# Where VectorE takes the dot products of gathered groups 4 to 7 in its order

## The chip, the cores and the metric

One Trainium2 chip, one of its cores. The metric is the device time of one execution in microseconds (us); of several runs the median is given. The engines are TensorE (PE in the profile), its weight loads (PEld), VectorE (DVE), ScalarE (ACT), GpSimd (POOL) and SyncE (SP).

## The reference, cut to what matters

64 sequences of 256 tokens pass a small tower: a two-layer reversible stream with a feed-forward network and hashed attention, a linear-attention block, and a product-key memory. Only the last layer matters here. For each token and each of 8 heads it takes the best 8 of 128 x 128 experts, and gathers two rows of 128 numbers for each:

```
s, idx = top_k(sub_scores, 8)                      # two halves per head
best_s, best_pos = top_k(s[0][:, None] + s[1][None, :], 8)
indices = take_along_axis(all_idx, best_pos)       # 64 expert numbers per token
x = einsum('nd,nhkd->nhk', q_tok, w_down[indices])
vals = gelu(x) * softmax(best_s)
out = einsum('nhk,nhkd->nd', vals, w_up[indices])
```

`q_tok` is the layer-normalised output of the tower (`z`), and the result is added to the tower's output.

## The kernel before

A sequence is one iteration of a loop of 64 (62 of them in a hardware loop, the last two written out). Its 256 tokens are two tiles of 128 partitions. Each tile has 64 expert numbers per token. So an iteration gathers 128 times 128 rows of 256 floats from `table` into `ring`: one indirect DMA of GpSimd (L410) per slot. They come in 8 groups of 16. Groups 0 to 3 are tile 0, groups 4 to 7 tile 1. `ring` has four places, so group g of one iteration reuses the place of the group four before it.

A group passes five stages:

- GpSimd issues its 16 gathers. It waits first for the expert numbers of the tile (`index_ready`, handed over by `hand_over_numbers`, the cast into `x_index` at L1173) and for a free place (`slots_free`).
- VectorE takes 16 dot products (`dots`, L1200) with `x_expert`. Each half of 8 waits for the landing of its half of the gathers.
- ScalarE applies the gelu (`bend`, L802), and VectorE multiplies with the gate (`values`, L1207).
- ScalarE scales the 16 second halves of the rows with those values (`scale_rows`, L807).
- TensorE adds them up in PSUM by identity matmuls (`experts`, L627), and that frees the place. After four groups `finish` (L1212, L1214) takes the sum out to `out_rows`, and SyncE stores it.

The tower of later sequences is interleaved by hand with these groups. In VectorE's `head(it)` the tower of sequence it+1 goes from the hashed attention to the top-k and ends with the handing over of the numbers of tile 0 of it+1. In `tail(it)` come the rest of the groups of `it`, tile 1's numbers of it+1, groups 0 and 1 of it+1, and the first part of the tower of it+2. Every engine runs its instructions in the order in which they are written; between engines there are only semaphores.

The steps of VectorE's head in question are `second_ffn` (L1103, waits for TensorE's second feed-forward matmuls L482), `normalise` of `h` into `xhat` (its last step is L964), `linear_attention` (`kv_diag`, L1108, waits for matmul L595), `linear_attention_out` (`h2` at L1112, waits for matmul L605, then `normalise` into `z`), `finish(0)`, four `top_halves` (L1124 and L1129, wait for matmuls L618), `choose` (ending with L1155 and L1157), `mark(0)` (L1162, L1164), `sum_numbers` (L1168) and the cast L1173. Between `kv_diag` and `h2` stand matmul L602, ScalarE's `boT` (L793) and matmul L605.

TensorE's order in the head is: groups 0, 1 and 2, the second feed-forward, the linear attention, group 3, the transposes of `z` and the top-k scores, then groups 4 and 5. The tail starts with the feed-forward of it+2.

Of the kernel before, what the change touches and what calls it, by code (L numbers as in the profile page):

```python
# [52 lines left out]
GROUP = 16  # L53
# [46 lines left out]
def build(nc, ids, emb, pos, vecs, consts, b2, wqk, wv, wo, rots, w1, w2, wblk, wq, keysT, table, out):  # L100
    batches = ids.shape[1] // TILES
    vocabulary = emb.shape[0]
    with ExitStack() as ctx:
# [594 lines left out]
        def _(act):  # L698
# [34 lines left out]
            def turned(it, n, scale=None, bias=None):  # L733
                act.wait_ge(xT_in_psum.sem, xT_in_psum.at(it, n + 1))
                if scale is None:
                    ins = act.activation(xT[:, :], ps_tr[:, 0:SEQ], ACT.Copy)
                else:
                    ins = act.activation(xT[:, :], ps_tr[:, 0:SEQ], ACT.Identity, bias=vec[:, bias:bias + 1], scale=vec[:, scale:scale + 1])  # L738
                ins.then_inc(xT_ready.sem, 1)
# [29 lines left out]
            def exponentials(it, heads):  # L769
                for n in heads:  # L770
                    act.wait_ge(scores_in_psum.sem, scores_in_psum.at(it, n + 1))
                    act.activation(weights[:, n, :, :].rearrange("p t s -> p (t s)"), ps_pair[n % 2][:, :], ACT.Exp).then_inc(weights_ready.sem, 1)  # L772
# [6 lines left out]
            def second_ffn(it):  # L779
                turned(it, 2, LN2B_S, LN2B_B)  # L780
                feed_forward(it, 1)
# [13 lines left out]
            def softmax(it):  # L795
                act.wait_ge(shifted_ready.sem, shifted_ready.at(it, 1))
                act.activation(exps[:, :, :].rearrange("p h k -> p (h k)"), shifted[:, :, :].rearrange("p h k -> p (h k)"),
                               ACT.Exp).then_inc(exps_ready.sem, 1)

            def bend(g, it):  # L800
                act.wait_ge(dots_ready.sem, dots_ready.at(it, g + 1))
                act.activation(gelu[:, g % 2, :], dot[:, g % 2, :], ACT.Gelu_apprx_tanh).then_inc(gelu_ready.sem, 1)  # L802

            def scale_rows(g, it, rows=range(GROUP)):
                act.wait_ge(value_ready.sem, value_ready.at(it, g + 1))
                for s in rows:
                    ins = act.activation(ring[:, g % RING, s, 1, :], ring[:, g % RING, s, 1, :], ACT.Copy,  # L807
                                         scale=value[:, g % RING, s:s + 1])
                if rows[-1] == GROUP - 1:
                    ins.then_inc(scaled.sem, 1)  # L810

            def head(it, tower=True):

                if tower:
                    exponentials(it + 1, range(EARLY_HEADS, HEADS))
                scale_rows(0, it)
                bend(1, it)
                scale_rows(1, it)
                bend(2, it)
                scale_rows(2, it)  # L820
                if tower:
                    attention_out(it + 1)
                bend(3, it)

                scale_rows(3, it, range(0, 10))
                if tower:
                    second_ffn(it + 1)
                scale_rows(3, it, range(10, GROUP))
                if tower:
                    linear_attention(it + 1)  # L830
                bend(4, it)
                if tower:
                    linear_attention_out(it + 1)
                    turned(it + 1, 4)
                bend(5, it)
                scale_rows(4, it)
                scale_rows(5, it)
                if tower:
                    softmax(it + 1)

            def tail(it, tower=True, groups=True, next_one=True):

# [49 lines left out]
        def _(dve):  # L892
# [299 lines left out]
            def dots(g, it, rows=range(GROUP)):  # L1192

                t = g // (GROUPS // TILES)
                for s in rows:
                    if s % (GROUP // 2) == 0:
                        half = gathered[g][2 * s // GROUP]
                        dve.wait_ge(half.sem, half.at(it, 16 * GROUP // 2))
                    row = ring[:, g % RING, s, 0, :]
                    ins = dve.scalar_tensor_tensor(row, row, 1.0, x_expert[:, t, :], ALU.mult, ALU.mult, accum_out=dot[:, g % 2, s:s + 1])  # L1200
                if rows[-1] == GROUP - 1:
                    ins.then_inc(dots_ready.sem, 1)

            def values(g, it):

                dve.wait_ge(gelu_ready.sem, gelu_ready.at(it, g + 1))
                dve.tensor_tensor(value[:, g % RING, :], gelu[:, g % 2, :], x_gate[:, g, :], ALU.mult).then_inc(value_ready.sem, 1)  # L1207
# [11 lines left out]
            first, second = range(0, GROUP // 2), range(GROUP // 2, GROUP)  # L1219

            def head(it, tower=True):


                if tower:
                    thresholds(it + 1, BITS_2)
                values(1, it)
                if tower:
                    thresholds(it + 1, BITS_3)
                dots(2, it, first)
                if tower:  # L1230
                    chunks(it + 1)

                for n in range(HEADS):
                    if tower:
                        pick(it + 1, n)
                    if n < 4:
                        dots(2, it, second[2 * n:2 * n + 2])
                    elif n == 4:
                        values(2, it)
                if tower:  # L1240
                    dve.drain()
                    attention_mean(it + 1)
                dots(3, it)
                if tower:
                    attention_out(it + 1)
                values(3, it)
                if tower:
                    normalise(it + 1, y1, xhat)
                    half_sums(it + 1)
                dots(4, it)  # L1250
                if tower:
                    second_ffn(it + 1)
                    normalise(it + 1, h, xhat)
                dots(5, it, range(0, 10))
                if tower:
                    linear_attention(it + 1)
                dots(5, it, range(10, GROUP))
                if tower:
                    linear_attention_out(it + 1)
                finish(0, it)  # L1260
                values(4, it)

                for pair in range(HEADS // 2):
                    if tower:
                        top_halves(it + 1, pair)
                    dots(6, it, first[2 * pair:2 * pair + 2])
                    if pair == 0:
                        values(5, it)
                if tower:
                    choose(it + 1)  # L1270
                    mark(0)
                    sum_numbers()
                    hand_over_numbers(0)

            def tail(it, tower=True, groups=True, next_one=True):

                if tower:
                    embed(it + 2)  # L1280
                if groups:
                    dots(6, it, second)
                    dots(7, it, first)
                if next_one:
                    mark(1)
                    gate_sums(it + 1)
                if tower:
                    first_ffn(it + 2)
                if groups:
                    values(6, it)  # L1290
                if next_one:
                    sum_numbers()
                    hand_over(0)
                    hand_over_residual(0)
                    gates(0)
                if tower:
                    heads(it + 2)
                if groups:
                    dots(7, it, second)
                if next_one:  # L1300
                    hand_over_numbers(1)
                    dots(0, it + 1)
                if groups:
                    values(7, it)
                if tower:
                    sides(it + 2)
                if next_one:
                    dve.drain()
                    hand_over(1)
                    gates(1)  # L1310
                if tower:
                    buckets(it + 2, range(TILES))
                if next_one:
                    dots(1, it + 1)
                if tower:
                    thresholds(it + 2, BITS_1)
                if groups:
                    finish(1, it)
                if next_one:
                    hand_over_residual(1)  # L1320
                    values(0, it + 1)
# [90 lines left out]
```

## Time and profile before

| what | value |
|---|---|
| runs | 10809.09, 10838.76, 10836.75 us |
| median of the runs | 10836.75 us |
| profiled execution, its own time | 10818.83 us |
| its span from the first to the last instruction | 10817.0 us |
| TensorE | busy 62% of the span |
| VectorE | busy 77% |
| ScalarE | busy 36% |
| GpSimd | busy 75% |
| mean granted TensorE clock | 0.747 |
| the 16 DMA engines | some 33 to 36% busy |

Busy time of an engine counts its instructions alone. What an engine waits for is told by the view of waits, and the order within one iteration by the timeline. All timeline rows further down are from one iteration in the middle, whose first gather starts at 5000.23 us and whose successor's starts at 5166.85 us.

### The profile page before, as it was taken

How to read it: one execution, taken by the hardware profiler on the slowest of the kernel's cores; microseconds unless marked ns; L12 is line 12 of the kernel's file. 1: busy time of each engine (PE TensorE's matmuls, PEld its weight loads, DVE VectorE, ACT ScalarE, POOL GpSimd, SP SyncE). 2: the span in 40 equal slices, each digit the busy share in tenths (PEclk: the TensorE clock that was granted, in tenths of full speed). 3: DMA queues.
4: the chain of work that ended last, by engine and by line, in shares of the span. 5: the costliest groups of instructions: out<-in, count | busy, mean ns of one | idle time of the engine just before them, and what ended most of it. 6: DMA issues, size and time to landing. Idle time of an engine off the chain costs nothing.

```text
span 10817.0 us, 119189 instructions
## 1 busy us (share of the span) xinstructions
PE 6655.2 (62%) x20045; PEld 3835.0 (35%) x20045; DVE 8313.6 (77%) x41122; ACT 3857.7 (36%) x10956; POOL 8117.7 (75%) x8325
## 2 busy tenths in 40 slices
PE   4566666665666666666666666666566666666663
PEld 3333333333333333333333333333333333333331
DVE  6777787787787777877877778778778777787783
ACT  1333333333333333333333333333333333333332
POOL 6777777777777777777777777777777777777777
PEclk6777777777777777777777777777777777777776
DMA  7333333333333333333333333333333333333333
GB/s 102 102 104 104 104 103 103 104 103 103 103 104 103 103 103 104 103 103 104 103 103 103 104 103 102 103 104 103 103 103 103 103 103 103 104 102 103 103 103 98
DMA packets 431579, 1115.07 MB, mean 103 GB/s; under 512 B 137297, under 2 KB 165458, under 8 KB 430162
## 3 DMA queue, kind: packets, MB, share of 16 engines
q0 software_dynamic: 397312, 1082.66, 36.1%
q1 hardware_dynamic: 31250, 25.97, 0.7%
q14 instruction: 513, 4.20, 0.1%
q10 hardware_dynamic: 2496, 2.10, 0.1%
q8 instruction: 8, 0.13, 0.0%
HBM read 1093.54 MB, written 16.65 MB: 103 GB/s over the span
## 4 chain that ended last, share of the span: by engine, by line
POOL 53%; issue 19%; DVE 18%; PE 7%; DMA 2%; DVEq 1%; ACT 0%; POOLq 0%; ACTq 0%; PEldq 0%
POOL ring L410 52%; DVE half_i L1129 5%; DVE half_s L1124 3%; PE ps_mix L627 2%; DMA ring<-table,x_index 2%; DVE best_p L1155 1%; DVE expert L1168 1%; DVE ring L1200 1%; POOL ring L397 1%; DVE masked_v L1164 1%; DVE best_s L1149 1%; PE ps_pair L602 1%; PE ps_pair L605 1%; PE ps_wide L618 1%; PE ps_wide L508 1%
## 5 line engine op out<-in xcount | busy, mean ns | idle before, releaser
L410 POOL DMA_INDIRECT ring<-table,x_index x8192 | 7988.4, 975 | 2639.7 <-issue 2492.1
L627 PE MATMUL ps_mix<-ring,cst 128*128 128x512 f32 x4096 | 2434.9, 753 | 794.0 <-ACT ring L807 793.9
L807 ACT ACTIVATE ring<-ring,value 128x128 f32<-128x128 f32 x8192 | 2452.5, 388 | 588.2 <-DVE value L1207 588.2
L1200 DVE SCALAR_TENSOR_TENSOR ring<-ring,x_expert 128x128 f32<-128x128 f32 x8192 | 1837.2, 285 | 1066.6 <-DMA ring<-table,x_index 1061.8
L627 PEld LDWEIGHTS ps_mix<-ring,cst 128*128 128x128 f32 x4096 | 985.2, 249 | 2040.6 <-issue 1156.7
L549 PE MATMUL ps_wide<-masked_v,weights 128*128 128x272 f32 x4096 | 1006.3, 400 | 27.6 <-DVE picked L1072 23.5
L469 PE MATMUL ps_tr<-cst,xhat 128*128 128x128 f32 x512 | 147.4, 382 | 1343.4 <-DVE xhat L964 1343.3
L549 PEld LDWEIGHTS ps_wide<-masked_v,weights 128*128 128x128 f32 x4096 | 758.8, 190 | 290.6 <-DVE picked L1072 117.9
L1200 DVE DVE_READ_ACCUMULATOR ring<-ring,x_expert 128x1 f32 x8192 | 653.9, 80 | 0.0
L469 PEld LDWEIGHTS ps_tr<-cst,xhat 128*128 128x128 f32 x512 | 65.4, 177 | 1479.0 <-DVE xhat L964 1470.4
L1076 DVE TENSOR_REDUCE hashed<-picked 128x136 f32<-128x544 f32 x512 | 548.3, 1071 | 46.7
L1042 DVE SCALAR_TENSOR_TENSOR below<-ps_tr,probe 96x256 f32<-96x256 f32 x896 | 376.5, 420 | 260.7 <-issue 199.1
L802 ACT ACTIVATE gelu<-dot 128x16 f32<-128x16 f32 x512 | 107.8, 211 | 1291.5 <-DVE ring L1200 1290.8
L738 ACT ACTIVATE xT<-ps_tr,vec 128x256 f32<-128x256 f32 x192 | 108.3, 564 | 1194.5 <-PE ps_tr L469 1194.5
L1072 DVE TENSOR_TENSOR picked<-ps_wide,own 128x272 f32<-128x272 f32 x1024 | 400.2, 432 | 96.2 <-PE ps_wide L549 96.2
L602 PE MATMUL ps_pair<-bqT,kv_diag 128*128 128x256 f32 x128 | 77.6, 709 | 618.1 <-DVE kv_diag L1108 618.1
L772 ACT ACTIVATE weights<-ps_pair 128x512 f32<-128x512 f32 x512 | 284.6, 595 | 415.0 <-PE ps_pair L520 413.0
L475 PE MATMUL ps_wide<-xT,w_sb 128*128 128x256 f32 x1024 | 370.9, 524 | 83.8 <-ACT xT L738 83.8
L520 PE MATMUL ps_pair<-qT,kT 32*128 32x256 f32 x2048 | 383.7, 422 | 55.6 <-ACT weights L772 55.6
L618 PE MATMUL ps_wide<-key_x,xT 128*128 128x256 f32 x1024 | 342.6, 478 | 0.0
L618 PE MATMUL ps_pair<-key_x,xT 128*128 128x256 f32 x1024 | 329.5, 463 | 0.0
L1062 DVE TENSOR_TENSOR masked_v<-v_one,seen 128x1088 f32<-128x1088 f32 x256 | 319.3, 1307 | 4.8
(202 smaller groups left out, 10401.3 us busy)
## 6 DMA issues: line engine op xcount, KB each, us to landing
ring<-table,x_index POOLq DMA_INDIRECT x8192, 2.9
out<-out_rows SPq DMA_DIRECT2D x128, 64.0 KB, 2.6
emb_rows<-emb_all SPq DMA_DIRECT2D x63, 128.0 KB, 2.6
emb_all<-ring SPq DMA_DIRECT2D x7, 1024.0 KB, 20.6
ring<-emb,ids_col POOLq DMA_INDIRECT x126, 13.1
w_sb<-w ACTq DMA_DIRECT2D x2, 512.0 KB, 4.7
emb_all<-ring SPq DMA_DIRECT2D x1, 896.0 KB, 10.9
masked_v<-wq ACTq DMA_DIRECT2D x1, 512.0 KB, 8.1
```

Of the source, the lines that this page charges most:

```text
L410: pool.indirect_dma_start(out=ring[:, g % RING, s, :, :].rearrange("p a d -> p (a d)"), out_offset=None, in_=table, in_offset=bass.Indirec ...
L475: mm = pe.matmul(ps_wide[0][:, c * SEQ:(c + 1) * SEQ], w1_sb[:, layer, c, :], xT[:, :], start=True, stop=True)
L520: mm = pe.matmul(ps_pair[n % 2][:, t * SEQ:(t + 1) * SEQ], kT[rows, n // 4, t * P:(t + 1) * P], qT[rows, n // 4, :], start=True, stop=True)
L549: mm = pe.matmul(pv_bank(head, t)[:, 0:MASKED], weights[:, head, kt, t * P:(t + 1) * P], masked_v[:, kt, head, :, :].rearrange("p c v -> p ...
L618: mm = pe.matmul(halves_bank(n)[:, t * 2 * EXPERTS:(t + 1) * 2 * EXPERTS], xT[:, t * P:(t + 1) * P], key_x[:, n, :, :].rearrange("p c e -> ...
L627: mm = pe.matmul(ps_mix[:, :, :], ident, ring[:, g % RING, 4 * n:4 * n + 4, 1, :], start=(first and n == 0), stop=(g % (GROUPS // TILES) = ...
L807: ins = act.activation(ring[:, g % RING, s, 1, :], ring[:, g % RING, s, 1, :], ACT.Copy, scale=value[:, g % RING, s:s + 1])
L1042: dve.scalar_tensor_tensor(below[:, :], keys, 0.5 / (1 << bit), probe[:, 0:1].to_broadcast([3 * ORDERS, SEQ]), ALU.mult, ALU.is_lt, accum_ ...
L1072: ins = dve.tensor_tensor(picked[:, head % 2, t, :, :], pv_bank(head, t)[:, 0:MASKED].rearrange("p (c v) -> p c v", v=VC), own[:, t, HASHE ...
L1076: dve.tensor_reduce(hashed[:, head, :, :, :].rearrange("p t r v -> p (t r) v"), picked[:, head % 2, :, :, :].rearrange("p t (r c) v -> p ( ...
L1129: ins = dve.max_index(half_i[:, t, n, half, :], half_s[:, t, n, half, :], view[:, t, half, :])
L1200: ins = dve.scalar_tensor_tensor(row, row, 1.0, x_expert[:, t, :], ALU.mult, ALU.mult, accum_out=dot[:, g % 2, s:s + 1])
```

## The change

On VectorE three things move in `head`, and one in `tail`. Group 4's second eight dots go from before `second_ffn` to behind the normalisation that follows it. Group 5's 16 dots leave their places around `linear_attention` and go four at a time behind each of the four `top_halves`; `linear_attention_out` follows `linear_attention` at once. Group 6's first eight dots leave the places between the top-k pairs and join its second eight in `tail`, behind the handing over of tile 0's numbers and `embed`. `values(4)` goes behind the first `top_halves`, and `values(5)` behind `choose`. On ScalarE `scale_rows(4)` goes ahead of `bend(5)`, and `softmax` ahead of `scale_rows(5)`. No instruction is added or removed. The other engines' programs stay as they were.

```diff
-                bend(5, it)
                 scale_rows(4, it)
+                bend(5, it)
+                if tower:
+                    softmax(it + 1)
                 scale_rows(5, it)
-                if tower:
-                    softmax(it + 1)
...
-                dots(4, it)
+                dots(4, it, first)
                 if tower:
                     second_ffn(it + 1)
                     normalise(it + 1, h, xhat)
-                dots(5, it, range(0, 10))
+                dots(4, it, second)
                 if tower:
                     linear_attention(it + 1)
-                dots(5, it, range(10, GROUP))
-                if tower:
                     linear_attention_out(it + 1)
                 finish(0, it)
-                values(4, it)
                 for pair in range(HEADS // 2):
                     if tower:
                         top_halves(it + 1, pair)
-                    dots(6, it, first[2 * pair:2 * pair + 2])
                     if pair == 0:
-                        values(5, it)
+                        values(4, it)
+                    dots(5, it, range(4 * pair, 4 * pair + 4))
                 if tower:
                     choose(it + 1)
+                values(5, it)
...
-                    dots(6, it, second)
+                    dots(6, it)
```

## Rows read from the trace of the kernel before

**Rows 1.** Page: busy time of the engines; group of the gathers (busy, mean ns | idle).
```profile
PE 6655.2 (62%) x20045; PEld 3835.0 (35%) x20045; DVE 8313.6 (77%) x41122; ACT 3857.7 (36%) x10956; POOL 8117.7 (75%) x8325
L410 POOL DMA_INDIRECT ring<-table,x_index x8192 | 7988.4, 975 | 2639.7 <-issue 2492.1
```

**Rows 2.** View of waits: engine, line, what ended the wait; us, times, longest.
```profile
POOL ring L410 <- issue: 2492.1, 8105, 22.7
POOL ring L410 <- DVE x_index L1173: 140.3, 63, 2.8
POOL ring L410 <- PE ps_mix L627: 7.3, 24, 0.3
DVE ring L1200 <- DMA ring<-table,x_index: 1061.8, 235, 19.5
```

**Rows 3.** Timeline of GpSimd at two iterations' first gathers: start, duration, [idle before, releaser].
```profile
5000.23 0.94 POOL L410 DMA_INDIRECT ring<-table,x_index  x1 [1.55 <-DVE x_index L1173]
...
5162.78 1.26 POOL L410 DMA_INDIRECT ring<-table,x_index  x1 [0.30 <-issue]
5166.85 0.94 POOL L410 DMA_INDIRECT ring<-table,x_index  x1 [2.81 <-DVE x_index L1173]
```

**Rows 4.** Timeline of VectorE from group 4's second half to `h2`.
```profile
5105.18 0.29 DVE L1200 SCALAR_TENSOR_TENSOR ring<-ring,x_expert 128x128 f32<-128x128 f32 x1 [0.49 <-DMA ring<-table,x_index]
...
5106.94 0.42 DVE L1103 SCALAR_TENSOR_TENSOR h<-ps_wide,half_sum 128x256 f32<-128x256 f32 x1
...
5110.05 0.60 DVE L964 TENSOR_SCALAR xhat<-h,moments,rstd 128x128 f32<-128x128 f32 x2
5115.14 0.29 DVE L1200 SCALAR_TENSOR_TENSOR ring<-ring,x_expert 128x128 f32<-128x128 f32 x1 [4.49 <-DMA ring<-table,x_index]
...
5125.19 0.29 DVE L1200 SCALAR_TENSOR_TENSOR ring<-ring,x_expert 128x128 f32<-128x128 f32 x1 [8.23 <-DMA ring<-table,x_index]
...
5125.62 0.29 DVE L1108 TENSOR_TENSOR kv_diag<-ps_wide,cst 128x128 f32<-128x128 f32 x1
...
5128.91 0.43 DVE L1112 SCALAR_TENSOR_TENSOR h<-ps_pair,h 128x256 f32<-128x256 f32 x1 [1.74 <-PE ps_pair L605]
```

**Rows 5.** Timeline of TensorE in the same stretch and up to the next iteration.
```profile
5104.85 2.05 PE L482 MATMUL ps_wide<-w_sb,hidT 128*128 128x128 f32 x16
...
5114.34 0.90 PE L595 MATMUL ps_wide<-bkv 128*128 128x128 f32 x4
5115.17 0.60 PE L570 MATMUL ps_wide<-key_bias,ones_bf 3*128 3x512 bf16 x2
...
5125.96 1.22 PE L602 MATMUL ps_pair<-bqT,kv_diag 128*128 128x256 f32 x2 [10.19 <-DVE kv_diag L1108]
...
5149.84 8.35 PE L627 MATMUL ps_mix<-ring,cst 128*128 128x512 f32 x16
5169.80 0.48 PE L469 MATMUL ps_tr<-cst,xhat 128*128 128x128 f32 x1 [11.61 <-DVE xhat L964]
```

**Rows 6.** Timeline of ScalarE: `bqT`, and the scaling of group 4.
```profile
5114.58 0.47 ACT L789 ACTIVATE bqT<-ps_wide,bn_bias 128x256 f32<-128x256 f32 x1 [0.47 <-PE ps_wide L592]
...
5135.60 4.78 ACT L807 ACTIVATE ring<-ring,value 128x128 f32<-128x128 f32 x16 [0.42 <-DVE value L1207]
```

**Rows 7.** Timeline of VectorE from the first top-k pair to the hand-over.
```profile
5136.40 1.75 DVE L1124 MAX8 half_s<-ps_wide 128x8 f32<-128x128 f32 x8 [0.84 <-PE ps_wide L618]
...
5160.84 0.82 DVE L1162 TENSOR_TENSOR masked_v<-best_bf,cand 128x1280 bf16<-128x1280 bf16 x1
5161.73 1.49 DVE L1164 TENSOR_TENSOR masked_v<-masked_v,pair_i 128x1280 f32<-128x1280 bf16 x1
...
5165.66 0.20 DVE L1173 CAST x_index<-expert 128x64 int32<-128x64 f32 x1
```

**Rows 8.** Timeline of VectorE: group 1's second half, in the same iteration.
```profile
5043.64 0.29 DVE L1200 SCALAR_TENSOR_TENSOR ring<-ring,x_expert 128x128 f32<-128x128 f32 x1 [1.17 <-DMA ring<-table,x_index]
```

**Rows 9.** Timeline of GpSimd: two gathers beside `mark(1)` (L1162, L1164 from 5006.44 to 5008.83).
```profile
5006.58 1.50 POOL L410 DMA_INDIRECT ring<-table,x_index  x1 [0.30 <-issue]
5008.38 1.27 POOL L410 DMA_INDIRECT ring<-table,x_index  x1 [0.30 <-issue]
```

More of the change, by code:

```diff
@@ L834, in head @@
                     turned(it + 1, 4)
+                scale_rows(4, it)
                 bend(5, it)
-                scale_rows(4, it)
-                scale_rows(5, it)
                 if tower:
                     softmax(it + 1)
+                scale_rows(5, it)
             def tail(it, tower=True, groups=True, next_one=True):
```

## The prediction

> **What bounds the kernel now.** I read the page's busy times first. VectorE and GpSimd are level, at 77 and 75% [rows 1], so the shares decide nothing. The view of waits does. GpSimd's idle time has two parts [rows 2]. In 8105 cases nothing ended the pause: without the single start-up one of 22.7 us these are (2492.1 - 22.7) / 8104 = 0.305 us each. That pause stands between any two gathers, so a gather's own pitch is 0.975 + 0.305 = 1.28 us, and 128 of them cost 163.8 us. The other part is 63 waits for `x_index`, 140.3 us in all. A free place in the ring (L627) never held GpSimd longer than the usual 0.3 us. The distance between two first gathers is 166.6 us here [rows 3]. So GpSimd issues without a break, except once an iteration, when it has issued group 7 and tile 0's numbers of the next sequence are not there. That pause is 1.55 or 2.81 us long, of which 0.305 would be there anyhow.
>
> Why are the numbers late? VectorE hands them over at the end of its head, and on the way it sits idle for gathers: 1061.8 us in all [rows 2], 16.6 us an iteration. In the iteration shown it idles 0.49 us for group 4's second half, 4.49 and 8.23 us for the halves of group 5 [rows 4]. The tower, whose numbers GpSimd wants, is queued behind these dots. So the loop is: gathers of group 5 land at 5125.19, VectorE works 40.5 us up to the cast at 5165.66 [rows 7], and GpSimd starts 1.19 us after that.
>
> **The change, part by part.** I replay the iteration shown with the durations of its rows.
>
> *Group 4's second half behind the second normalisation.* This gains nothing by itself: `h` (L1103) starts at 5106.94 and the matmuls that it needs (L482) end at 5106.90 [rows 4, 5]. The eight dots stood exactly in that wait. So `xhat` is done at 5110.65, as before. Then the eight dots run (data since 5105.18). A dot costs (5125.62 - 5125.19) / 2 = 0.215 us [rows 4], eight 1.7 us, to 5112.4. They cover part of the way to `kv_diag`, whose matmul L595 ends at 5115.24 [rows 5]; VectorE idles 2.9 us there. That idle time is new and bounded from above by the rows: nothing in front of L595 on TensorE or ScalarE is moved.
>
> *Group 5 out of the way.* `kv_diag` starts at 5115.3 instead of 5125.62, 10.3 us earlier. What was late behind it follows: L602 needs `kv_diag`, `bqT` (ends 5115.05, [rows 6]) and its own queue (L570 ends 5115.77), so it starts at 5115.8 instead of 5125.96, 10.2 us earlier. ScalarE's `bend(4)` stands in front of `boT`; group 4's dots end at 5112.4, before `bqT` does, so it costs nothing there. `h2` comes at 5118.7 instead of 5128.91. VectorE's wait in front of it, 1.74 us before, becomes about 3.1 us, as the six dots that covered it are gone. From here to the first pair TensorE's order is the old one, and group 3's values are long made. So `finish(0)`, the transposes of `z`, the scores and the first pair (5136.40, [rows 7]) all come 10.2 us earlier.
>
> *Dots between the pairs.* Sixteen of group 5 stand where eight of group 6 stood: eight more, +1.7 us. Their data are there: the second half landed at 5125.19 and is wanted behind the third pair, after 5136. The two `values` in this stretch only change places. So the cast moves by -10.2 + 1.7 = -8.5 us, to 5157.2. GpSimd could start at 5158.4 and ends group 7 at 5164.04 [rows 3]; its next gather goes at 5164.34. The lead is 5.9 us, and the wait is gone, both of its sizes.
>
> *Group 6 behind the hand-over.* Eight dots more in the tail, +1.7 us there. The tail begins 8.5 us earlier, so its dots are still 6.8 us earlier than before.
>
> *The places in the ring*, which now decide. Group 4: `values(4)` follows the first pair, about 4 us after 5126.2, so at 5130.5, which is 5 us earlier than before; its scaling takes 4.78 us [rows 6]. Group 5 is the one that is delayed: `values(5)` stands behind `choose`, whose last step is just ahead of 5160.84 [rows 7]. 8.5 us off gives 5152.3. Scaling then ends at 5157.1. TensorE's sums of two groups took 8.35 us [rows 5], one takes 4.2: 5161.3. GpSimd wants this place for group 1, 16 gathers behind 5164.34, at 5184.8: 23 us to spare. The feed-forward of it+2 stands behind it on TensorE and wants to start at 5169.80 - 8.5 = 5161.3 [rows 5], so it loses next to nothing. `softmax` on ScalarE waits for `choose` in front of `scale_rows(5)`; `values(5)` comes later than that anyhow. SyncE's store and load follow `finish(0)` and get earlier.
>
> *Does the lead add up?* No. VectorE then meets group 1's second half, where it waits already now in some iterations (1.17 us in this one, [rows 8]). It waits there longer, by what it has gained over GpSimd, and from there to group 4 everything stands as it stood.
>
> The sum: 140.3 - 63 x 0.305 = 121.1 us. The last iteration has no tower and ends with the landing of group 7 in both kernels. Against the profiled execution: 10818.8 - 121.1 = 10697.7. The median of the runs is 17.9 us above that execution. Whether this rest is the size of the waits (which go) or of the gathers (which stay) no row tells; I carry half of it: **10707 us**, -1.2%. More than the wait is not to be had here, as 128 gathers still cost 163.8 us.
>
> **What the gathers themselves do** is the unknown. Two gathers beside `mark(1)` took 1.50 and 1.27 us [rows 9], against 0.95 for an undisturbed one [rows 3]: 0.87 us for one `mark`. `mark(0)` meets the last gathers of group 7, of which the last took 1.26 [rows 3], 0.31 us more, so between 0.31 and 0.87 us. It will meet gathers at another phase. I take no change, and 0.35 us an iteration either way as the bound, 22 us.
>
> The Trainium skill has a rule that speaks against the change here ("SBUF — State Buffer", section "Who interferes with whom"): a VectorE instruction with two SBUF inputs contends with a GpSimd instruction that reads SBUF, and the pair of ports is an exclusive lock for a whole instruction. The trace agrees that there is contention, but the two instructions of `mark(1)` last 0.82 + 1.49 us and their gathers lost 0.87. By the rule in full the result would be the last rival below.
>
> **The rivals.** *One quantum of the wait stays.* The waits come in two sizes, 1.25 us apart, which is one gather. If the new idle times in front of `kv_diag` and `h2` are longer than in the replay, because TensorE or ScalarE takes longer in that stretch, the lead of 5.9 us shrinks. One size left costs 63 x 1.25 = 79 us: 10776. It needs some 7 us more than replayed, in a stretch that is 8 us long (`xhat` at 5110.65 to `h2` at 5118.7). Chance 0.05.
>
> *No change.* The wait keeps its size if the hand-over comes 8.4 us later than replayed: 10819 to 10837. That is also the case if something else that I do not see holds it, or if the change does not do what it says. Against it stand the 12.7 us of idle time of rows 4, which no other instruction needs. Chance 0.07.
>
> *Slower.* GpSimd no longer pauses, so every lengthening of a gather counts in full. If both `mark`s held the gathers for their whole 2.31 us, where they now cost 0.31 and 0.87, that is 2.00 + 1.44 = 3.4 us an iteration, against 1.9 gained: +1.5 us, 63 times, on the 10818.8 of before: 10913. It decides from 1.9 us an iteration on. Against it: `mark(1)` already runs beside unbroken gathers and costs 0.87. Chance 0.05.
>
> **How the numbers follow.** The forecast has 0.83. Its own range is 10697.7 with the runs' spread around the profiled execution (-9.7, +20) and the 22 us of the gathers: 10666 to 10740. For part of the first rival I draw the upper end to 10755. A measurement of this kernel tells about 0.3% (32 us) from no change. Faster by more than that: forecast and first rival, 0.88; within it 0.07; slower 0.05.
>
> **What would show it.** In the profile of the changed kernel the waits of GpSimd for `x_index` should have gone, and the distance of first gathers be near 163.8 us. VectorE should wait some 3 us in front of L1108 and of L1112, none for group 5, and longer for the second halves of groups 0 and 1. The cast L1173 should come some 6 us before GpSimd ends group 7. I am wrong if GpSimd waits for L627 or L1173, or if its mean gather is over 0.99 us.

## The result and the profile after

| | before | after |
|---|---|---|
| median of the runs taken together (8 each) | 10838.66 us | 10809.99 us |
| lowest to highest | 10809.09 to 10846.04 | 10806.68 to 10813.38 |
| profiled execution, its own time | 10818.83 | 10812.83 |
| its span | 10817.0 | 10811.0 |

The ratio is 0.9975 (0.9964 to 0.9986). The change moves the time by a quarter of a per cent, where 1.2% was forecast, and 10809.99 us lies above the upper end of the range, 10755. Between the two profiled executions the difference is 6.0 us, between the medians 28.7.

Page of the changed kernel: busy times and the group of the gathers, as in [rows 1].
```profile
PE 6605.4 (61%) x20045; PEld 3734.2 (35%) x20045; DVE 8308.3 (77%) x41122; ACT 3858.2 (36%) x10956; POOL 8231.4 (76%) x8325
...
L410 POOL DMA_INDIRECT ring<-table,x_index x8192 | 8101.3, 989 | 2519.2 <-issue 2515.9
```
View of waits of the changed kernel, as in [rows 2].
```profile
POOL ring L410 <- issue: 2515.9, 8181, 22.3
...
DVE ring L1200 <- DMA ring<-table,x_index: 729.6, 149, 21.6
...
DVE kv_diag L1108 <- PE ps_wide L595: 207.5, 64, 4.8
...
DVE h L1112 <- PE ps_pair L605: 195.1, 64, 3.5
...
DVE h L1103 <- PE ps_wide L482: 139.7, 63, 2.5
```
The row for `x_index` is gone, so GpSimd never waits for its numbers any more. Its idle time in front of L410 fell by 2639.7 - 2519.2 = 120.5 us; the working had 121.1. Yet GpSimd's busy time on the same 8192 gathers rose by 8101.3 - 7988.4 = 112.9 us: a gather takes 989 ns instead of 975. The two leave -7.6 us, against -6.0 in the span. So most of the time that was won at the hand-over went into longer gathers. Over 56 iterations in the middle, the mean idle time in front of an iteration's first gather goes from 2.24 to 0.30 us, the sum of its 128 gathers from 124.82 to 126.64 us.

Where do they get longer? GpSimd, changed kernel: the two gathers that run beside `mark(0)` and `mark(1)`, the first gather of the next iteration, and one beside `rot_hit`.
```profile
5149.63 2.23 POOL L410 DMA_INDIRECT ring<-table,x_index  x1 [0.30 <-issue]
...
5163.58 2.22 POOL L410 DMA_INDIRECT ring<-table,x_index  x1 [0.30 <-issue]
...
5166.11 0.95 POOL L410 DMA_INDIRECT ring<-table,x_index  x1 [0.30 <-issue]
...
5198.77 1.97 POOL L410 DMA_INDIRECT ring<-table,x_index  x1 [0.30 <-issue]
```
VectorE, same stretch: `h`, `kv_diag` and `h2` of the head; `mark(0)`, the cast, `mark(1)`, `rot_hit`.
```profile
5105.59 0.42 DVE L1103 SCALAR_TENSOR_TENSOR h<-ps_wide,half_sum 128x256 f32<-128x256 f32 x1 [2.44 <-PE ps_wide L482]
...
5113.82 0.29 DVE L1108 TENSOR_TENSOR kv_diag<-ps_wide,cst 128x128 f32<-128x128 f32 x1 [2.73 <-PE ps_wide L595]
5116.16 0.42 DVE L1112 SCALAR_TENSOR_TENSOR h<-ps_pair,h 128x256 f32<-128x256 f32 x1 [2.05 <-PE ps_pair L605]
...
5148.66 0.82 DVE L1162 TENSOR_TENSOR masked_v<-best_bf,cand 128x1280 bf16<-128x1280 bf16 x1
5149.55 1.49 DVE L1164 TENSOR_TENSOR masked_v<-masked_v,pair_i 128x1280 f32<-128x1280 bf16 x1
...
5153.50 0.20 DVE L1173 CAST x_index<-expert 128x64 int32<-128x64 f32 x1
...
5162.60 0.82 DVE L1162 TENSOR_TENSOR masked_v<-best_bf,cand 128x1280 bf16<-128x1280 bf16 x1
5163.49 1.49 DVE L1164 TENSOR_TENSOR masked_v<-masked_v,pair_i 128x1280 f32<-128x1280 bf16 x1
...
5198.69 1.23 DVE L1022 TENSOR_TENSOR rot_hit<-rot_abs,rot_max 128x1024 bf16<-128x1024 f32 x1
```
Read the two views against each other. `mark(0)`'s product (L1164) ends at 5149.55 + 1.49 = 5151.04, and the gather that began in it ends at 5149.63 + 2.23 = 5151.86, 0.82 us later. `mark(1)`'s ends at 5164.98, its gather at 5165.80: again 0.82. In the kernel before it is the same: the second gather of [rows 9] ends at 5009.65 and L1164 at 5008.83, 0.82 us apart; the first ends at 5008.08, 0.82 us behind L1162. In the 56 iterations 112 gathers meet an L1164, in each kernel, and this distance is 0.82 us for the median and for the 10th and the 90th of a hundred. So such a gather is **held until the VectorE instruction ends**. What differs is when the gather asks, its phase. Taking that moment as 0.13 us after its start (what is left of an undisturbed 0.95 us if 0.82 come behind the hold), 111 of the 112 ask some 1.18 us into L1164 in the kernel before, and lose 0.31 us each. In the changed kernel 64 ask some 0.22 us and 37 some 0.45 us into it, and lose 1.27 and 1.04 us.

Each lengthening over an undisturbed gather (the median, 0.947 us before and 0.949 after), put down to the VectorE instruction whose end lies 0.82 us before the gather's own, in us an iteration (56 iterations):

| instruction | before | after |
|---|---|---|
| the marks: L1162 and L1164 | 1.38 | 2.28 |
| L1022, `rot_hit` | 0.35 | 0.97 |
| L1082, mean over hashes | 0.76 | 0.82 |
| L1200, the dots | 0.68 | 0.65 |
| all others | 0.49 | 0.52 |
| sum | 3.66 | 5.24 |

The sum L1168, a reduction with one SBUF input, doesn't do this: in the changed kernel 168 gathers ask inside it (2.3 us long, more than 0.2 us after its start), and they take 0.94 to 0.95 us from the 10th to the 90th of a hundred. Nor does L1072, a product of the same kind as L1164 with one of its two inputs in PSUM: 127 gathers ask inside it and lose 0.00 us. So it isn't the operation, but where its inputs lie. One SBUF input is no safe sign, though: 63 gathers ask in the last 0.03 us of an L964 (`xhat`, one such input) and all end 0.82 us behind it.

### The profile page after: what moved, and what is told of

Its sections match the earlier page's. It is cut to its first block, busy times and chain, and to the rows that moved or that the text cites. A ratio compares the mean times of both kernels' runs of the same rounds, so it can differ in the third digit from the quotient of the medians.

```text
span 10811.0 us, 119189 instructions
## 1 busy us (share of the span) xinstructions
PE 6605.4 (61%) x20045; PEld 3734.2 (35%) x20045; DVE 8308.3 (77%) x41122; ACT 3858.2 (36%) x10956; POOL 8231.4 (76%) x8325
## 4 chain that ended last, share of the span: by engine, by line
POOL 71%; issue 23%; DVE 3%; PE 1%; DVEq 0%; DMA 0%; POOLq 0%; ACT 0%; ACTq 0%; PEldq 0%
POOL ring L410 70%; POOL ring L397 1%; DVE ring L1200 0%; PE ps_mix L627 0%; DVEq L895 0%; DVE half_i L1129 0%; DVE half_s L1124 0%; DVE below L1042 0%; DMA ring<-emb,ids_col 0%; DVE picked L1072 0%; DVE masked_v L1062 0%; POOLq L407 0%; PE ps_wide L508 0%; DVE hashed L1076 0%; DMA ring<-table,x_index 0%
## 5 line engine op out<-in xcount | busy, mean ns | idle before, releaser
L410 POOL DMA_INDIRECT ring<-table,x_index x8192 | 8101.3, 989 | 2519.2 <-issue 2515.9
L627 PE MATMUL ps_mix<-ring,cst 128*128 128x512 f32 x4096 | 2554.1, 781 | 2233.4 <-ACT ring L807 2233.4
L1200 DVE SCALAR_TENSOR_TENSOR ring<-ring,x_expert 128x128 f32<-128x128 f32 x8192 | 1840.3, 287 | 734.3 <-DMA ring<-table,x_index 729.6
L627 PEld LDWEIGHTS ps_mix<-ring,cst 128*128 128x128 f32 x4096 | 1021.7, 260 | 3552.0 <-ACT ring L807 2361.7
L1200 DVE DVE_READ_ACCUMULATOR ring<-ring,x_expert 128x1 f32 x8192 | 661.0, 81 | 0.0
L1072 DVE TENSOR_TENSOR picked<-ps_wide,own 128x272 f32<-128x272 f32 x1024 | 399.9, 431 | 58.5 <-PE ps_wide L549 58.5
L767 ACT ACTIVATE rot_abs<-ps_wide 128x1024 f32<-128x1024 f32 x128 | 131.1, 1024 | 564.5 <-DVE rot_side L1013 564.5
L1062 DVE TENSOR_TENSOR masked_v<-v_one,seen 128x1088 f32<-128x1088 f32 x256 | 319.6, 1309 | 4.7
L475 PE MATMUL ps_wide<-xT,w_sb 128*128 128x256 f32 x1024 | 260.4, 398 | 83.9 <-ACT xT L738 83.9
L520 PEld LDWEIGHTS ps_pair<-qT,kT 32*128 32x128 f32 x2048 | 245.3, 191 | 188.0 <-ACT weights L772 108.1
## 6 DMA issues: line engine op xcount, KB each, us to landing
ring<-emb,ids_col POOLq DMA_INDIRECT x126, 12.6
```

Source lines behind the costliest of these rows:

```text
L410: pool.indirect_dma_start(out=ring[:, g % RING, s, :, :].rearrange("p a d -> p (a d)"), out_offset=None, in_=table, in_offset=bass.Indirec ...
L520: mm = pe.matmul(ps_pair[n % 2][:, t * SEQ:(t + 1) * SEQ], kT[rows, n // 4, t * P:(t + 1) * P], qT[rows, n // 4, :], start=True, stop=True)
L627: mm = pe.matmul(ps_mix[:, :, :], ident, ring[:, g % RING, 4 * n:4 * n + 4, 1, :], start=(first and n == 0), stop=(g % (GROUPS // TILES) = ...
L1062: ins = dve.tensor_tensor(masked_v[:, t, n, :, :], v_one[:, t, n, :].unsqueeze(2).to_broadcast([P, 4, HASHES * CHUNKS, VC]), seen[:, t, HA ...
L1072: ins = dve.tensor_tensor(picked[:, head % 2, t, :, :], pv_bank(head, t)[:, 0:MASKED].rearrange("p (c v) -> p c v", v=VC), own[:, t, HASHE ...
```

## The experiments

Two theories. **A, the hold**: a gather that asks while a VectorE instruction with two SBUF inputs runs stands until that instruction ends, so what is lost depends on how long the instruction is and where in it the gather asks. **B, no pause**: GpSimd without its pause, with more of VectorE's work beside its gathers, makes each of them a little longer, whichever instruction that is. By A, cutting one long instruction into pieces gives the time back and so does shifting it by a fraction of a gather; by B neither does. Every kernel stands against runs of the kernel before on the same chip: 10810.17 us for the first four, 10814.64 for the next four, 10806.67 for the last two.

**1. The changed kernel with the marks' product in four pieces** (same work, same order).
```diff
-                step(dve.tensor_tensor(choice.rearrange("p c (n k) -> p c n k", k=TOPK), is_choice.rearrange("p c (n k) -> p c n k", k=TOPK),
-                                       pair_i[:, n, :].rearrange("p n c -> p c n").unsqueeze(3).to_broadcast([P, CAND, HEADS, TOPK]), ALU.mult))
+                for c in range(0, CAND, 5):
+                    ins = dve.tensor_tensor(choice[:, c:c + 5, :].rearrange("p c (n k) -> p c n k", k=TOPK),
+                                            is_choice[:, c:c + 5, :].rearrange("p c (n k) -> p c n k", k=TOPK),
+                                            pair_i[:, n, c:c + 5].rearrange("p n c -> p c n").unsqueeze(3).to_broadcast([P, 5, HEADS, TOPK]), ALU.mult)
+                step(ins)
```


> The changed kernel, with the product of each mark (L1164, 1.49 us on VectorE) cut into four instructions of 5 candidates. Theory A (a gather that GpSimd begins while a two-input VectorE instruction runs is held until that instruction's end): in the changed kernel the two marks hold one gather each, by 1.04 and 1.28 us; pieces of some 0.4 us can hold one only by up to 0.3 us, a second one may be hit, so 0.3 to 0.6 us a mark. That saves 1.1 to 1.7 us an iteration, 70 to 107 us: 10700 to 10740 us, mean gather 0.976 to 0.981 us instead of 0.989. Theory B (gathers are longer because GpSimd never pauses any more, whatever VectorE runs): no change, 10810 us, 0.989.

Measured: 10640.14 us, ratio 0.9841 (0.9825 to 0.9858), 60 us below the expected range of A. Its group of gathers, from its page:
```profile
L410 POOL DMA_INDIRECT ring<-table,x_index x8192 | 7940.7, 969 | 2518.2 <-issue 2518.2
```
VectorE at one `mark(1)` (the four pieces are grouped, x4):
```profile
5091.33 0.82 DVE L1162 TENSOR_TENSOR masked_v<-best_bf,cand 128x1280 bf16<-128x1280 bf16 x1
5092.22 1.70 DVE L1165 TENSOR_TENSOR masked_v<-masked_v,pair_i 128x320 f32<-128x320 bf16 x4
```
GpSimd there:
```profile
5092.31 1.22 POOL L410 DMA_INDIRECT ring<-table,x_index  x1 [0.30 <-issue]
```
The gather starts 5092.31 - 5092.22 = 0.09 us behind the product, just as at 5163.58 in the changed kernel, but it loses 1.22 - 0.95 = 0.27 us instead of 1.27. It ends at 5093.53; the first piece, of 0.49 us in the view of lines, ends at 5092.71, which is 0.82 us earlier. Only the piece that was running held it. The busy time of the gathers falls by 160.6 us, and the lengthening put down to the product from 2.23 to 0.49 us an iteration. More than the 2.23 - 0.49 = 1.74 us was won, as the gathers at L1022 and L1082 now meet those at another point too (sum 3.03 instead of 5.24 us). Some 25 of the 160.6 us are no holds: the undisturbed gather is 0.946 us in this execution and 0.949 in that of the changed kernel. B has no place for this: the same work stood beside the same gathers.

**2. The same, with `rot_hit` (L1022) and the mean's product (L1082) in four pieces too.**
```diff
+                    for o in range(0, ORDERS, 8):
+                        ins = dve.tensor_tensor(rot_hit[:, o:o + 8, :], rot_abs[:, t, o:o + 8, :],
+                                                rot_max[:, o:o + 8].unsqueeze(2).to_broadcast([P, 8, ROTS]), ALU.is_equal)
...
+                for n in range(0, TILES * ORDERS, 16):
+                    ins = dve.tensor_tensor(hashed_n[:, n:n + 16, :], every[:, n:n + 16, 0:DH],
+                                            inv_sum[:, n:n + 16].unsqueeze(2).to_broadcast([P, 16, DH]), ALU.mult)
```


> As after_marks4, and two more two-input instructions cut in four: rot_hit (L1022, 1.23 us, twice an iteration) and the product of the attention mean (L1082, 1.23 us). In the changed kernel gathers beside them lose 0.97 and 0.82 us an iteration. Theory A: pieces of 0.35 us leave 0.2 us of each, so another 1.2 to 1.5 us an iteration less than after_marks4: 10610 to 10660 us, mean gather near 0.965 us. Theory B: 10810 us.

Measured: 10605.02 us, 0.9812 (0.9795 to 0.9828), 5 us below what A expected. All lengthenings are 2.38 us an iteration now.
```profile
L410 POOL DMA_INDIRECT ring<-table,x_index x8192 | 7897.5, 964 | 2517.1 <-issue 2509.5
```

**3. The kernel before with the same three cuts**, the order of its dots untouched.
```diff
+                    for o in range(0, ORDERS, 8):
...
+                for n in range(0, TILES * ORDERS, 16):
...
+                for c in range(0, CAND, 5):
```


> The kernel before, with the same three products cut in four. There GpSimd waits for the numbers, so only what the gathers of groups 0 to 5 lose counts (mark(1) 0.87, rot_hit 0.32, attention mean 0.76 us): Theory A: 1.0 to 1.4 us an iteration less, 10750 to 10775 us, and the wait for x_index stays at 1.5 to 3 us an iteration. Against after_all4 the change is then worth about 1%, four times what it is worth without the cuts. Theory B (gathers are lengthened by the lack of a pause): 10838 us.

Measured: 10795.93 us, 0.9988 (0.9979 to 0.9998): a miss, by 21 us from the near end of what was expected. Its page:
```profile
L410 POOL DMA_INDIRECT ring<-table,x_index x8192 | 7940.4, 969 | 2664.5 <-issue 2489.5
```
Its waits:
```profile
POOL ring L410 <- DVE x_index L1180: 165.8, 63, 3.2
```
The gathers got 7988.4 - 7940.4 = 48.0 us shorter, and the wait for the numbers 165.8 - 140.3 = 25.5 us longer, which leaves 22.5 between the two profiled executions; the medians are 14.2 us apart. There VectorE's way from group 5's landing to the cast sets the end, and gathers that are over sooner wait for it. So with the instructions cut the change is worth 10605.02 / 10795.93 = 0.982, or 190.9 us: the wait, 165.8 - 63 x 0.305 = 146.6, and 7940.4 - 7897.5 = 42.9 on the gathers. Uncut it was worth 0.9975. The forecast gain is there, and the hold of three instructions was eating it.

**4. The kernel before with group 6's move alone.**
```diff
-                    dots(6, it, first[2 * pair:2 * pair + 2])
...
-                    dots(6, it, second)
+                    dots(6, it)
```


> One part alone: the kernel before, with group 6's first eight dots moved behind the hand-over; groups 4 and 5 and ScalarE as before. The cast gets 1.7 us earlier (8 dots of 0.215 us), so the wait of 1.25 or 2.50 us beyond the usual pause falls to 0 or 1.25. Theory A: the period falls by up to 1.7 us, less what mark(0) now takes from the gathers that used to be a pause (up to 1 us): 10740 to 10800 us. If only the move of group 5 counts: 10838 us.

Measured: 10727.82 us, 0.9922 (0.9905 to 0.9938), 12 us below the expected range. A smaller edit, and a larger gain than the whole change. Page and waits:
```profile
L410 POOL DMA_INDIRECT ring<-table,x_index x8192 | 7997.4, 976 | 2539.9 <-issue 2512.5
```
```profile
POOL ring L410 <- DVE x_index L1173: 26.4, 17, 1.6
```
The 1.7 us by which the hand-over comes earlier take the wait away in 46 of 63 iterations, and the gathers get only 9.0 us longer in all.

**5. The changed kernel again**, without an edit, as the measure for the next two.

> The changed kernel once more, for comparison with the kernels of this group on one chip. 10807 to 10813 us; if the kernel before runs at 10810 us here, as in the last group, the ratio is 1.000 rather than 0.9975, as only the time of the kernel before (10809 to 10846 us so far) moves from run to run.

Measured: 10786.6 us, 0.9976 (0.9967 to 0.9985), mean gather 985 ns: the same ratio on another chip. Both the time, by 20 us, and the ratio of 1.000 that was expected were missed. An undisturbed gather takes 0.946 us in this profile, where the same kernel had 0.949 in the first; over 8192 gathers that is 25 us, about what lies between the two profiled executions (10785.81 and 10812.83 us). What sets those 3 ns is not shown.

**6. The changed kernel with one step put ahead of `mark(1)`**: the sum of the gates (0.28 us long), which stood right behind it. `mark(1)` starts 0.36 us later; nothing is added.
```diff
-                    mark(1)
-                    gate_sums(it + 1)
+                    gate_total(it + 1)
+                    mark(1)
+                    gate_inverse()
```


> The changed kernel with the sum over the exponentials (L1177, 0.28 us and 0.08 us of draining) taken ahead of mark(1), its reciprocal behind it as before: no instruction more or less, mark(1) starts 0.36 us later. Theory A (held until the end of the instruction): the gather that now asks 0.22 us after the start of mark(1)'s product, and is held 1.28 us, then asks 0.06 us before the end of the compare (L1162) and is held 0.07 us, the next one 0.31 us: 0.38 us in place of 1.13 on the mean, 0.75 us an iteration, 47 us: 10755 to 10770 us. Theory B (any work beside the gathers, or the lack of a pause, lengthens them): no change, 10810 us.

Measured: 10736.0 us, 0.9927 (0.9913 to 0.994), 50.6 us less than run 5; the time expected was 19 us higher, as it was reckoned from 10810 us. VectorE in its profile:
```profile
5147.98 0.28 DVE L1177 TENSOR_REDUCE exp_sum<-exps 128x16 f32<-128x128 f32 x1
5148.34 0.82 DVE L1162 TENSOR_TENSOR masked_v<-best_bf,cand 128x1280 bf16<-128x1280 bf16 x1
5149.23 1.49 DVE L1164 TENSOR_TENSOR masked_v<-masked_v,pair_i 128x1280 f32<-128x1280 bf16 x1
```
GpSimd:
```profile
5148.96 1.02 POOL L410 DMA_INDIRECT ring<-table,x_index  x1 [0.30 <-issue]
5150.28 1.26 POOL L410 DMA_INDIRECT ring<-table,x_index  x1 [0.30 <-issue]
```
The first gather now asks near the end of L1162 and loses 0.07 us, the second near the end of L1164 and loses 0.31. That is 0.38 us at `mark(1)` instead of the 1.28 of run 5.

**7. The changed kernel with both of these steps ahead of `mark(1)`**, a shift of 0.70 us.
```diff
-                    mark(1)
                     gate_sums(it + 1)
+                    mark(1)
```


> The same with sum and reciprocal ahead of mark(1): it starts 0.70 us later. Theory A: the gather asks in the middle of the compare (0.4 us before its end) and is held 0.41 us, the next one 0.31 us: 0.72 us in place of 1.13, 26 us: 10775 to 10790 us, so less is won than by the shift of 0.36 us, although the shift is larger. Theory B: 10810 us.

Measured: 10761.16 us, 0.9946 (0.9932 to 0.996), 25.4 us less than run 5, and 14 below the time expected, for the same reason. In its trace the two gathers at `mark(1)` lose 0.39 and 0.31 us, 0.70 together. Twice the shift gives half the gain. By A the shifts are worth 63 x (1.28 - 0.38) = 57 and 63 x (1.28 - 0.70) = 37 us at `mark(1)`; measured were 50.6 and 25.4. Both in the order that A says; that the larger shift wins less speaks against B, and against a mere delay. The two intervals just touch, but the losses at `mark(1)` are the same in every iteration in the middle of each trace.

**8. Run 2 with the comparison (L1162) in two and the attention mask's product (L1062) in pieces of one head.**
```diff
+                for c in range(0, CAND, 10):
...
+                        for h0 in range(4 * four, 4 * four + 4):
+                            n = slice(h0, h0 + 1)
```


> The best version so far, after_all4, with two more products cut: the compare of the marks (L1162, 0.37 us of lengthening an iteration left) in two, and the masked values (L1062, 0.48 us left) in one instruction per head. VectorE gets some 1 us longer and has 6.7 us of lead. Theory A: 0.4 to 0.6 us an iteration less, 10565 to 10585 us. Theory B: as after_all4, 10605 us.

Measured: 10592.56 us, 0.9797 (0.9784 to 0.981), 8 us short of what was expected. The best version that ran. The mask's product in pieces of 0.43 us holds four gathers an iteration where the whole one of 1.31 us held one, and costs 0.69 us where it cost 0.40 in run 2: that cut did not pay. The pieces of L1162 hold nothing any more, where the whole ones cost 0.37 us in run 2.
```profile
L410 POOL DMA_INDIRECT ring<-table,x_index x8192 | 7879.4, 962 | 2522.4 <-issue 2516.6
```
Page of the same kernel, busy times:
```profile
PE 6607.4 (62%) x20045; PEld 3732.4 (35%) x20045; DVE 8439.7 (80%) x42978; ACT 3859.9 (36%) x10956; POOL 8007.9 (76%) x8325
```
VectorE is busy 131.4 us longer than in the changed kernel, for its smaller pieces, and the time still falls by 2%: it has waits to put that in.

**9. The change without group 6's move** (its first eight dots stay ahead of `choose`, behind the last pair).
```diff
+                for pair in range(HEADS // 2):
+                    dots(6, it, first[2 * pair:2 * pair + 2])
...
-                    dots(6, it)
+                    dots(6, it, second)
```


> The changed kernel without the move of group 6: its first eight dots stay ahead of choose (behind the last pair), the other eight in the tail. The cast is then 6.8 us earlier than before instead of 8.5, which is still more than the wait. Theory A: GpSimd never waits for the numbers; mark(0) begins 1.7 us later against the gathers than in the changed kernel, which is a gather's pitch of 1.25 and 0.45 us; a shift of 0.45 us brought less holding for mark(1), so the same is expected of mark(0): 1.04 us down to 0.4 to 0.7, 20 to 40 us below the changed kernel, 0.993 to 0.996 of the kernel before. If the two moves are worth their sum, this would be slower than the changed kernel.

Measured: 10736.95 us, 0.9933 (0.9916 to 0.9949); mean gather 981 ns, no wait for `x_index`. The eight dots less between `mark(0)` and `mark(1)` bring the two 1.72 us closer (13.94 to 12.22), and the marks cost 1.82 us an iteration instead of 2.28. At 12.22 us `mark(1)` costs 0.87 us, as in the kernel before, which has the same distance; at 13.9 it costs 1.26 to 1.28 in the changed kernel, in run 5 and in run 4. So it is group 6's move that made `mark(1)` dearer. All lengthenings together are 4.61 us instead of 5.24, which over 63 iterations is 40 us; the two ratios are 0.0042 apart, or 45 us.

**10. Run 4 with the three cuts**, against the kernel before:
```diff
+                    for o in range(0, ORDERS, 8):
...
+                for n in range(0, TILES * ORDERS, 16):
...
+                for c in range(0, CAND, 5):
...
-                    dots(6, it, first[2 * pair:2 * pair + 2])
...
-                    dots(6, it, second)
+                    dots(6, it)
```


> Group 6's move alone (only_group6), with the three products cut in four as in after_all4. Theory A: the holding is small, so what the wait for the numbers is worth shows: with the cuts alone 2.3 us an iteration were left of it beyond the usual pause; the cast gets 1.7 us earlier, so 0.6 us stay. 10680 to 10700 us, between before_all4 (10796) and after_all4 (10605). If group 6's move were all that counts, as with uncut products, it would be level with after_all4.

Measured: 10694.36 us, 0.9897 (0.988 to 0.9913). Its waits:
```profile
POOL ring L410 <- DVE x_index L1180: 120.9, 63, 2.0
```
With shorter gathers the wait for the numbers is back, in every iteration, though in run 4 it was nearly gone. So the moves of groups 4 and 5, added to group 6's, cost 10809.99 / 10838.66 against 0.9922, some 0.5%, while the gathers are held, and are worth 0.9812 against 0.9897, some 0.85%, once they are not.

## Why the prediction was wrong

*The bound and the wait: right.* GpSimd issued without a break but for the numbers, and the idle time that went is 120.5 us, where 121.1 was worked out. The pause between two gathers stayed at (2515.9 - 22.3) / 8180 = 0.305 us.

*VectorE's replay: right in its waits, short in the lead.* `kv_diag` waits 207.5 / 64 = 3.2 us and `h2` 195.1 / 64 = 3.0, worked out as 2.9 and 3.1. Group 5's dots wait no more, and what is left of L1200's waits (729.6 us) stands at the second halves of groups 0 and 1, 4.3 and 4.7 us each in the middle iterations. `h` at L1103 now waits 2.2 us for L482 where the eight dots stood, so group 4's move should gain nothing by itself, as said; no run has it alone. From the cast to the next first gather it is 10.1, 12.6, 10.1 and 8.8 us in four iterations in a row, where 7.1 (5157.2 to 5164.34) was replayed; no run shows why it is longer. GpSimd never waited for more than the usual pause at a place in the ring.

*What the gathers themselves do: the step that failed.* "I take no change, and 0.35 us an iteration either way as the bound, 22 us." It was +1.82 us an iteration (124.82 to 126.64), 112.9 us in all, and this one term ate 93% of the 121.1 us. Some 16 of the 112.9 us are the undisturbed gather's 0.949 us instead of 0.947, which run 5, with 0.946 for the same kernel, puts down to the execution or the chip and not to the kernel; the other 97 us are holds. The distance of first gathers, which was to be near 163.8 us, stayed at 165.7. Three errors stand in the term. Its 0.35 us has no working; it is near the 0.31 us of the last gather of [rows 3], and so at best a figure of the phases that the kernel before happened to have. `rot_hit` was not in it at all, and rose by 0.62 us. And the 0.87 us of [rows 9] was read as a partial contention, on the ground that `mark(1)` lasts 0.82 + 1.49 us. The rows had the answer: both gathers end 0.82 us behind the end of an instruction. They lost 0.56 and 0.31 us because that much of it was left when they asked, and a gather that asks early in L1164 loses up to some 1.3.

*The last rival had the mechanism* and 0.05 of the chance. Its price was too high (3.4 us an iteration), since it let every instruction of both marks cost its whole length. What the marks cost rose by 2.28 - 1.38 = 0.9 us. "`mark(1)` already runs beside unbroken gathers and costs 0.87" was no argument, as it held for one phase alone. The named sign of error, a mean gather over 0.99 us, was set too high: it came out at 0.989.

By the Trainium skill ("SBUF — State Buffer", sections "Who interferes with whom" and "Summary: rules for kernel authors") the port pair that the two engines share is an exclusive lock, and of a VectorE instruction with two SBUF inputs and a GpSimd instruction that reads SBUF the second to come is blocked fully until the first ends. The trace agrees for a gather that comes second, by the constant 0.82 us and by run 1, and not with the reading that I set against it. It doesn't agree for a gather that comes first: L1162 then takes 0.87 us instead of 0.82, and isn't held until the gather's end.

*"More than the wait is not to be had here"* was false too. Runs 2 and 8 win 205 and 222 us, as the gathers' own 975 ns held 28 ns of holds.

What was left in run 8 are further holds: of 2.11 us an iteration (16 ns a gather) 1.85 stand behind the dots (0.68), the mask's product (0.69) and the pieces of the other cut products. What stays open: run 6's profiled execution (10771.03 us) is 35 us above its median, of which its undisturbed gather of 0.949 us instead of run 5's 0.946 makes 25. So its rows show the hold at `mark(1)`, not the whole gain.

## What to carry to other kernels

Where GpSimd's gathers set the time, look at each gather that is longer than the shortest, and subtract the end of the VectorE instruction beside it from its own end: a constant difference means that it was held, and then its loss is a matter of phase and will change with any edit of VectorE's order. Cut VectorE's long two-input instructions into pieces of about 0.5 us before working on the order: here the cuts made the change worth 1.8% instead of 0.25%. Cut only what holds long: the mask's product cost 0.40 us an iteration whole, and 0.69 in pieces. And a bound for such a loss is the length of the whole instruction, not the largest loss that the trace happens to show.

## What the runs showed of the hardware

- A gather that asks during a VectorE instruction with two SBUF inputs ends 0.82 us behind that instruction, whatever its length (0.49 us in run 1, 0.82 for L1162, 1.49 for L1164). One that asks less than some 0.15 us after its start isn't held: in the changed kernel 37 gathers ask 0.14 us into an L1162 and lose nothing, while in run 9 some ask 0.19 us into an L1164 and lose 1.3. Where the gather asks first, the VectorE instruction is held a little instead: each of those 37 L1162 takes some 0.87 us, not 0.82.
- The holds set the gathers' phase themselves. After a hold the next gather comes 0.82 + 0.305 us behind the end of the instruction, so where `mark(1)` is met depends on its distance from `mark(0)`, which is 13.9 to 14.0 us in the changed kernel. That is why the loss at `mark(1)` is the same in 56 of 57 cases, and doesn't average out.
- Time taken off one engine in a loop in which two wait for each other can come back as a wait: the cuts won 48.0 us of gathers in the kernel before and gave 25.5 of them to the wait (run 3).
